# Attention tiles of four heads by 32 queries, with value columns as the moving operand

### What is the reference?

```python
B, T, C, D = 4, 512, 64, 1024        # batches, latents, context rows, width
H, KV, HD = 16, 4, 96                # G = 4 query heads share one key head
hidden = concat([context, latents])  # 64 + 512 = 576 keys
q = (latents @ Wq.T); k = (hidden @ Wk.T); v = (hidden @ Wv.T)
scores = einsum('bkgqd,bksd->bkgqs', q, k) / sqrt(HD)
attn = softmax(scores)
x = x + einsum('bkgqs,bksd->bkgqd', attn, v).reshape(b, 512, H * HD) @ Wo.T
x = x + ffn(layernorm(x))            # fake_quant on x, w_gate, w_up, h, w_down
...
```

### Which lines change?

A score tile holds four heads by 32 queries (every 16th query), so that the heads of a group share the tile's 128 rows; its 576 keys stand as two halves of 288 in two PSUM banks. In the product with the values the chances are the weights (128 columns) and 96 value columns move; the result has queries on partitions. The division by the row sum goes to the eviction of that result, and log(512) is added to the exponent's bias. A VectorE transpose in 32 by 32 blocks turns each step's result for the output projection, whose weight rows the host orders to match. The residual's rows are grouped four to a partition, and the lists of side work and the modelled times are changed with it.

```diff
-HIGH, LOW = 5.0, 5.9
+HIGH, LOW = 2.5, 3.4
+NI = 3
-HEADS = (0, 1, 3, 2)
-LAND, LATE, KEPT, TURN = 6.0, 5.0, 8.0, 6.4
+LAND, LATE, KEPT, TURN = 6.0, 5.0, 8.0, 4.2
 SIDE = (
-    "L20 L21 |", "Q10 |", "Q11 |", "Q12 |", "Q20 |", "Q21 |", ...
+    "L20 L21 |", "Q10 |", "Q11 Q12a |", "Q12b |", "Q20 |", "Q21 |", ...
...
 # engine orders
-            dve.append((t + 2.0, "invert", b, j, k))
+            if k == TT - 1:
+                dve.append((t + 3.0, "invert", b, j))
-            pool += [(t + 2.4, "scaled", b, j, k), (t + LOW, "low", b, j, k)]
+            pool.append((t + LOW, "low", b, j, k))
...
-            if HEADS[j % G] == G - 1:
-                sp.append((t + 0.78, "move_o", b, j // G))
+            dve.append((t + 1.6, "turn_o", b, j))
...
+    def queries(j, t, half):
+        kv, first = j // G, j % G + G * t
+        return q2[0:HD, kv % 2, half, :, :].rearrange("p g (i s) -> p s (g i)", s=4 * TT)[:, first, :]
+    def out_sum(t):
+        return ps_o[:, t * HD:(t + 1) * HD]
...
     def scores(t):
-        return ps_s[t % 2][:, 0:S]
+        return ps_s[t % 2][:].rearrange("p (h c) -> p h c", h=2)[:, :, 0:S // 2]
...
         def turn_p(b, j, t):
-            if t == 0 and head(b, j) >= 2:
-                sp.wait_ge(pv_done, head(b, j) - 1)
+            if head(b, j) >= 2:
+                sp.wait_ge(pv_done, tile(b, j, t) - 2 * TT + 1)
...
         def out_proj(use, part, n):
-            if t == 0 and h == 0:
-                pe.wait_ge(o_lo_s, head(b, (kv + 1) * G))
-                pe.wait_ge(o_moved, (b * KV + kv + 1) * QC * EV)
+            if h == 0:
+                pe.wait_ge(o_turned, head(b, kv * G + t) + 1)
...
         def score_tile(b, j, t):
-            if t == 0:
-                queries_ready(pe, b, kv, g)
+            if j % G == 0 and t == 0:
+                pe.wait_ge(q_moved, (b * KV + kv + 1) * QC * EV)
...
             for i, (l, hl) in enumerate(((qh, 0), (qh, 1), (ql, 0))):
-                nc.tensor.matmul(o[:, 0:T], l, k2[0:HD, hl, kv, 0:T], ...)
-                mm = nc.tensor.matmul(o[:, T:S], l, k2[0:HD, hl, kv, T:S], ...)
+                for c in range(2):
+                    mm = nc.tensor.matmul(o[:, c * 512:c * 512 + S // 2], l,
+                                          k2[0:HD, hl, kv, c * (S // 2):(c + 1) * (S // 2)], ...)
         def pv_tile(b, j, t):
-                for i in range(TT):
-                    pe.wait_ge(p_turned[i], (head(b, j) + 1) * EV)
-            nc.tensor.matmul(o, v_lo[:, row, kv, :], p[:, t, :], start=(t == 0), stop=False)
-            mm = nc.tensor.matmul(o, v_hi[:, row, kv, :], p[:, t, :], start=False, stop=(t == TT))
-            if t < TT:
-                nc.tensor.matmul(o, v_hi[:, t, kv, :], p[:, ST + t, :], start=False, stop=False)
+            pe.wait_ge(p_turned[t], (head(b, j) + 1) * EV)
+            p = pT[:, j % 2, :, t * P:(t + 1) * P]
+            for m in range(ST):
+                row = m if m < TT else TT + b % 2
+                nc.tensor.matmul(out_sum(t), p[:, m, :], v_lo[:, row, kv, :], start=(m == 0), stop=False)
+                nc.tensor.matmul(out_sum(t), p[:, m, :], v_hi[:, row, kv, :], start=False, stop=False)
+            for m in range(TT):
+                mm = nc.tensor.matmul(out_sum(t), p[:, ST + m, :], v_hi[:, m, kv, :], start=False, stop=(m == TT - 1))
+            mm.then_inc(pv_done, 1)
         def out_hi(b, j):
-            nc.scalar.activation(out_rows(j)[0], ps_o[0:HD, :], ACT.Copy, scale=1.0 / P_UP).then_inc(o_hi_s, 1)
+            for t in range(TT):
+                ins = nc.scalar.activation(out_part(t, 0), out_sums(t), ACT.Copy, scale=inverse(b, j, t))
+            ins.then_inc(o_hi_s, 1)
         def row_max(b, j, t):
-            nc.vector.tensor_reduce(neg_max[:, j % 2, t:t + 1], scores(t), AX.X, ALU.max,
-                                    negate=True).then_inc(mx_done, 1)
+            nc.vector.tensor_reduce(top, scores(t), AX.XY, ALU.max, negate=True).then_inc(mx_raw, 1)
+            dve.wait_ge(mx_raw, n + 1)
+            nc.vector.tensor_scalar(top, top, LOG_P_UP, None, ALU.add).then_inc(mx_done, 1)
         def out_lo(b, j):
-            nc.vector.scalar_tensor_tensor(lo, ps_o[0:HD, :], 1.0 / P_UP, hi, ALU.mult, ALU.subtract)
+            for t in range(TT):
+                ins = nc.vector.scalar_tensor_tensor(out_part(t, 1), out_sums(t), inverse(b, j, t), out_part(t, 0),
+                                                     ALU.mult, ALU.subtract)
+        def turn_o(b, j):
+            kv, t = divmod(j, G)
+            dve.wait_ge(o_lo_s, head(b, j) + 1)
+            if head(b, j) >= 2 * G:
+                filled(dve, (b if kv >= 2 else b - 1, ("WO", (kv - 2) % KV, t, 1)))
+            nc.vector.transpose(o2[:, kv % 2, t, :, :].rearrange("p c (i k) -> p c k i", k=TT),
+                                o_nat[:].rearrange("p h c k i -> p (h c) k i")).then_inc(o_turned, 1)
```

More of the change, by code:

```diff
@@ L1 @@
+import math
 from contextlib import ExitStack
@@ L29 @@
 P_UP = 2.0 ** 9
+LOG_P_UP = math.log(P_UP)
 AREA = 186368
@@ L126, in side_work @@
     ahead, rest = [side_items(s // H, part) for part in SIDE[s].split("|")]
-    values = [("PV", *divmod(s - 2, H), t) for t in range(ST)] if 2 <= s < B * H + 2 else []
+    values = [("PV", *divmod(s - 2, H), t) for t in range(TT)] if 2 <= s < B * H + 2 else []
     return ahead, values, rest
@@ L140, in cost @@
     if o[0] == "PV":
-        return (3 if o[3] < TT else 2) * 0.217
+        return (3 * TT + 2) * 0.0425
     if o[0] == "G":
@@ L372, in engine_events @@
             dve.append((t + -0.62, "max", b, j, k))
-            dve.append((t + 2.0, "invert", b, j, k))
+            if k == TT - 1:
+                dve.append((t + 3.0, "invert", b, j))
             act += [(t + 1.4, "exp", b, j, k), (t + HIGH, "high", b, j, k)]
-            pool += [(t + 2.4, "scaled", b, j, k), (t + LOW, "low", b, j, k)]
-            free = END["PV", *divmod(b * H + j - 2, H), TT] + 0.3 if b * H + j >= 2 else 0.0
+            pool.append((t + LOW, "low", b, j, k))
+            free = END["PV", *divmod(b * H + j - 2, H), k] + 0.3 if b * H + j >= 2 else 0.0
             sp.append((max(t + TURN, free), "turn_p", b, j, k))
-        elif o[0] == "PV" and o[3] == TT:
+        elif o[0] == "PV" and o[3] == TT - 1:
             b, j = o[1:3]
@@ L392, in engine_events @@
                 act.append((t + 0.1, "evac", b, u))
-                dve.append((t + 2.2, "evac", b, u))
+                dve.append((t + (0.8 if u == VALUES[-1] else 2.2), "evac", b, u))
             if u[0] == "Q" and u[2] == QC - 1:
@@ L406, in engine_events @@
     e, last = START[B], B - 1
-    values = END["PV", last, H - 1, TT]
+    values = END["PV", last, H - 1, TT - 1]
     sp += [(e - 68.0, "ln_tile", 0), (e - 47.0, "x_transpose", 0), (e - 42.0, "ln_tile", 1), (values + 4.0, "x_transpose", 1),
@@ L433 @@
 ACT_ORDER, DVE_ORDER, POOL_ORDER, SP_ORDER = engine_events()
+HEAD_STEPS = [(what, a[0] * H + a[1]) for _, what, *a in DVE_ORDER if what in ("invert", "out_lo")]
+assert all(HEAD_STEPS.index(("out_lo", h)) < HEAD_STEPS.index(("invert", h + NI)) for h in range(B * H - NI))
 def splits_before(n, slot):
@@ L537, in attention_tensors @@
         ("wo2", [P, 2, 2, HALF], F16),
-        ("o2", [P, 2, 2, QC, T], F16),
-        ("o3", [P, 2, T], F16),
+        ("o2", [P, 2, TT, 2 * QC, P], F16),
+        ("o_nat", [P, 2, QC, TT, 32], F16),
         ("stats", [P, 2, 6], F32),
-        ("small", [P, 48], F32),
+        ("small", [P, 52], F32),
     )
@@ L552, in attention_phase @@
     w_first, w_first_in, x2_out = kept.w_first, kept.w_first_in, kept.x2_out
-    (xc, xh, xnT, wq2, w_in, w_int, w_t, v_hi, v_lo, q2, k2, p_f, p_nat, pT, x_acc, wo2, o2, o3, stats, small) = tensors
+    (xc, xh, xnT, wq2, w_in, w_int, w_t, v_hi, v_lo, q2, k2, p_f, p_nat, pT, x_acc, wo2, o2, o_nat, stats, small) = tensors
     xnT_hi, xnT_lo = xnT[:, 0:KD, :], xnT[:, KD:2 * KD, :]
@@ L561, in attention_phase @@
     var_eps, rstd = small[:, 8:12], small[:, 12:16]
-    sums, inv_sum, neg_max = [small[:, a:a + 8].rearrange("p (j t) -> p j t", j=2) for a in (16, 24, 32)]
-    w_amax, w_inv = small[:, 40:42], small[:, 42:43]
+    sums, inv_sum = [small[:, a:a + NI * TT].rearrange("p (j t) -> p j t", j=NI) for a in (16, 28)]
+    neg_max = small[:, 40:48].rearrange("p (j t) -> p j t", j=2)
+    w_amax, w_inv = small[:, 48:50], small[:, 50:51]
     ps_g, ps_s = kept.ps_g, kept.ps_s
@@ L594, in attention_phase @@
     s_done = sem("s_done")
+    mx_raw = sem("mx_raw")
     mx_done = sem("mx_done")
@@ L597, in attention_phase @@
     p_high = sem("p_high")
-    p_scaled = sem("p_scaled")
     p_low = sem("p_low")
@@ L610, in attention_phase @@
     o_lo_s = sem("o_lo_s")
-    o_moved = sem("o_moved")
+    o_turned = sem("o_turned")
     def bank(use):
@@ L655, in tile, with out_part, out_sums, inverse @@
         return head(b, j) * TT + t
[L657 to L666, removed]
+    def queries(j, t, half):
+        kv, first = j // G, j % G + G * t
```

(90 more changed lines are left out.)

5 lines of the change are left out of this document (removed), and 18 rows, old and new, of the table SIDE.

### What did one profiled run look like?

The page is one execution under the profiler, slowest core; times in us unless marked ns, Lnnn a source line. Parts: engine busy times, 40 slices in busy tenths (PEclk is TensorE's granted clock), DMA queues, the critical chain, the costliest instruction groups (busy, mean ns, idle before and its releaser), DMA issues.

```text
span 1542.4 us, 23732 instructions
## 1 busy us (share of the span) xinstructions
PE 1487.8 (96%) x8007; PEld 752.8 (49%) x8007; DVE 1098.9 (71%) x2017; ACT 636.8 (41%) x1166; POOL 649.7 (42%) x843
## 2 busy tenths in 40 slices
PE   6999989999999999999999999978899999999999
PEld 3545445554444655444465544434444444444444
DVE  6345764666587456768566776763799999999996
ACT  4356554555456554555555555651111111111111
POOL 3178785555578545558755565671000000000000
PEclk9999999999999999999999999999999999999999
DMA  9199999889999985999989999997953333234233
GB/s 273 58 260 229 277 252 194 192 183 237 295 278 231 210 179 132 246 299 250 255 162 221 248 275 277 232 209 215 320 135 86 104 87 99 80 87 112 71 75 100
DMA packets 487663, 297.87 MB, mean 193 GB/s; under 512 B 405853, under 2 KB 444305, under 8 KB 486417
## 3 DMA queue, kind: packets, MB, share of 16 engines
q1 hardware_dynamic: 487569, 296.68, 77.8%
HBM read 143.13 MB, written 46.69 MB: 123 GB/s over the span
## 4 chain that ended last, share of the span: by engine, by line
PE 83%; SPq 7%; DMA 4%; DVE 3%; issue 1%; POOL 1%; ACT 1%; DVEq 0%; ACTq 0%
PE ps_s L1621 18%; PE ps_g L948 12%; PE ps_g L949 12%; PE ps_g L950 12%; PE ps_g L1666 9%; PE ps_s L1045 9%; SPq L819 4%; PE ps_o L1061 4%; PE ps_o L1062 4%; PE ps_o L1064 3%; DMA pT<-p_nat 2%; PE ps_s L1046 1%; SPq L799 1%; PE ps_g L1653 1%; DMA dn_q<-w_t 1%
## 5 line engine op out<-in xcount | busy, mean ns | idle before, releaser
L926 POOL TENSOR_TENSOR p_nat<-p_f,p_nat 128x512 f16<-128x512 f32 x256 | 304.4, 1189 | 106.0 <-ACT p_nat L1162 105.8
L921 POOL TENSOR_SCALAR p_f<-p_f,small 128x576 f32<-128x576 f32 x256 | 208.8, 816 | 286.8 <-DVE small L1284 286.0
L1279 DVE TENSOR_REDUCE small<-ps_s 128x1 f32<-128x576 f32 x256 | 192.2, 751 | 181.1 <-PE ps_s L1046 180.3
L1151 ACT ACTIVATE p_f<-ps_s,small 128x576 f32<-128x576 f32 x256 | 187.9, 734 | 161.6 <-DVE small L1279 157.8
L1162 ACT ACTIVATE p_nat<-p_f 128x576 f16<-128x576 f32 x256 | 173.3, 677 | 146.8 <-POOL p_f L921 80.3
L1621 PE MATMUL ps_s<-w_gu_sb,xT 128*128 128x512 bf16 (+1 forms) x1152 | 226.5, 357 | 5.7 <-DVE g_sb L1758 4.1
L1045 PE MATMUL ps_s<-k,q 96*128 96x512 f16 x768 | 223.5, 380 | 8.0 <-ACT p_f L1151 5.2
L1691 ACT ACTIVATE g_sb<-g_sb,sx 128x512 f32<-128x512 f32 (+1 forms) x128 | 74.5, 582 | 370.8 <-DVE g_sb L1758 328.4
L1606 POOL TENSOR_TENSOR rstd<-var_eps,minus_half 128x1 f32<-128x1 f32 x16 | 8.8, 547 | 419.9 <-DVE var_eps L1713 419.9
L1621 PEld LDWEIGHTS ps_s<-w_gu_sb,xT 128*128 128x128 bf16 x1152 | 112.3, 98 | 117.4 <-DVE g_sb L1758 8.8
L948 PE MATMUL ps_g<-xnT,wq 128*128 128x512 f16 x384 | 146.2, 381 | 3.3 <-DVE wq L1222 2.0
(11 more groups left out here) (124 smaller groups left out, 2490.2 us busy)
## 6 DMA issues: line engine op xcount, KB each, us to landing
w_in<-w_gu SPq DMA_DIRECT2D x40, 512.0 KB, 4.7
wq<-wq_c SPq DMA_DIRECT2D x36, 512.0 KB, 5.1
wo<-wo_c SPq DMA_DIRECT2D x24, 768.0 KB, 5.7
gu_q<-w_t SPq DMA_DIRECT2D x44, 256.0 KB, 4.6
w_in<-w_dn SPq DMA_DIRECT2D x8, 1376.0 KB, 7.0
x_ln<-x SPq DMA_DIRECT2D x17, 512.0 KB, 3.5
x_acc<-x SPq DMA_DIRECT2D x4, 2048.0 KB, 8.9
x<-x_acc SPq DMA_DIRECT2D x8, 1024.0 KB, 8.6
```

Source lines behind the costliest of these rows:

```text
L921: nc.gpsimd.tensor_scalar(f, f, inv_sum[:, j % 2, t:t + 1], P_UP, ALU.mult, ALU.mult).then_inc(p_scaled, 1)
L926: nc.gpsimd.tensor_tensor(h[:, S + C:2 * S], f[:, 0:T], h[:, 0:T], ALU.subtract)
L1151: nc.scalar.activation(p_f[:, tile(b, j, t) % NF, :], scores(t), ACT.Exp, bias=neg_max[:, j % 2, t:t + 1], accum_out=sums[:, j % 2, t:t + ...
L1279: nc.vector.tensor_reduce(neg_max[:, j % 2, t:t + 1], scores(t), AX.X, ALU.max, negate=True).then_inc(mx_done, 1)
```

### How long did it take before?

| What | Before |
|---|---|
| median of 3 runs (lowest, highest) | 1550.12 us (1545.04, 1554.08) |
| profiled execution: time, span | 1544.2 us, 1542.4 us |
| TensorE matmul busy | 1487.8 us (96%), x8007 |
| VectorE busy | 1098.9 us (71%), x2017 |
| ScalarE busy | 636.8 us (41%), x1166 |
| GpSimd busy | 649.7 us (42%), x843 |
| chain that ended last: TensorE, SyncE's queue, DMA, VectorE | 83%, 7%, 4%, 3% |
| stretch 750 to 900 us: TensorE, VectorE busy | 150.00, 99.93 of 150 us |

### Did it help?

Run time went up by 1.4%.

| What | Before | After |
|---|---|---|
| median (lowest, highest) | 1549.82 us (1545.04, 1554.08), 4 runs | 1571.71 us (1570.67, 1574.24), 4 runs |
| ratio to before, 95% interval | | 1.0145 [1.0112, 1.0177] |
| span of the profiled execution | 1542.4 us | 1569.6 us |
| TensorE busy; idle (span less busy) | 1487.8; 54.6 us | 1473.8; 95.8 us |
| mean granted clock; work lost to it, (1 - clock) x span | 0.994; 9 us | 0.977; 36 us |

What follows compares the result with a forecast made beforehand. TensorE's matmuls were taken to bound the attention (205.89 of 210 us). From 1549.82 us, 42 us saved in the value product and some 3 in the scores, less 8 us, gave 1513 us, between 1498 and 1552.

Steps and rivals of the forecast that it cites:

- 45 us less of matmul work: Attention matmuls: the product with the values saves 42 us over 64 heads, the scores some 3 us more.
- A matmul costs about its columns, with its weight load hidden: Attention on TensorE: weight loads hide at least once behind 30 ns; 96-column matmuls take about 0.043 us each.
- The opposite mechanism: Product with the values: weight loads of about 0.07 us hold matmuls, kernel about 1605 us; chance of slower 0.16.
- VectorE's added work: VectorE over the attention: transpose, small subtractions and additions against fewer inversions, some 90 us; almost four fifths busy, under TensorE.
- The four small subtractions: VectorE, per head: four small subtractions replace one of 675 ns, about 0.3 us more.
- I take 8 us off the gain: Attention: 8 us allowed for row maxima queuing behind longer VectorE work and DMA queues feeding transposes in less time.
- The DMA queues: Attention: at a share of 0.99, they must feed the same transposes in less time; within the 8 us allowance.
- the queue on VectorE that the forecast named: VectorE in the attention: row maxima queue behind longer work; within the 8 us allowance.

### Why was the prediction wrong?

The forecast was 1513 us, for 45 us less of matmul work and 8 us lost to other engines; measured were 1571.7 us, 1.45% over before. The matmul work fell by about 41 us; the losses were about 68 us.

- **A matmul costs about its columns, with its weight load hidden: right.** A 96-column matmul with a weight load of its own takes 42.5 ns from start to start, for a forecast of 43, and six of 288 columns take the 0.74 us that were said. At full clock the matmuls of the whole kernel went from 1478.5 to 1437.7 us, by the mean clock. The opposite mechanism that was named, matmuls held by a weight load of 0.07 us each, did not occur, though each load shows 98 ns; no run shows the 0.07 us. The kernel is slower for another reason. The Trainium skill, page "TensorE: Matmul & The Clock Gate", section "Back-to-back issue gap", gives N/2.4 + 2.5 ns as an isolated gap, by which 96 columns would take an estimated 42.5 ns, and about 81 ns at 128 columns for a sustained stream with weight loads; here streams of 14 such matmuls and more run at the first, and the measurement decides.
- **VectorE's added work, forecast at 90 us: too small.** It is 144 us (1098.9 to 1243.2). The transpose was put at 1.0 us from one that writes side by side; it writes at a stride of four elements and takes 1.91 us, and 0.98 us with contiguous writes. The four small subtractions cover 0.98 us a head (63.0 us in all), as was meant. This is not the main cause: with 85 us of that transpose taken away the kernel still took 1560.9 us, and the kernel before, with 102 us of VectorE work added that nobody waits for, took 1554.3 us.
- **The step that failed is "I take 8 us off the gain".** It took the attention as bound by matmuls before and after, and put all that other engines would take from the gain at 8 us; waits and the clock took about 68. The kernel before was just short of a second bound, with the DMA engines at a share of 0.99 from 330 to 540 us, and the matmuls' gain went into waits: idle time of TensorE rose by 41 us, and the clock, which fell to 1.2 GHz after waits of some 4 us, cost 27 us more.
- **A new wait wasn't in the forecast.** A tile of four heads needs all three query chunks of a group (128 of its 384 query channels each) and the DMA that gathers the fourth head's queries before the group's first tile. Before, the first tile needed one chunk: in the third batch, the row maximum of the second group's first tile started at 623.9 us, 4.5 us ahead of the end of the third chunk's eviction. After, TensorE waited 15.8 us for moved queries. With the fourth head's queries held at zero and never moved, the kernel took 1545.8 us, 26 us less than with the move: 14 us less idle time, and 11 us less busy time for the same matmuls at a mean clock of 0.988 for 0.977. Up to some 10 us of the 26 may be a shift between runs, as three edits of VectorE's work and one of the engines' order each gained as much.
- **The DMA queues were named, with a share of 0.99, and mis-sized.** With faster matmuls the same transposes and reloads are due in less time. With most of the reloads of query and output weights left out, the changed kernel gained 35 us and the kernel before 14, so this bound costs the change some 21 us more than it cost the kernel before, or some 11 with that shift. It shows at several places: the move of queries issued up to 10.9 us after they were ready, waits of 9.5 us in all for transposed tokens, and part of the 27.2 us of waits for the exponential. Of these, 8.8 us follow a part of ScalarE's work that waited for a transpose to land, and 4.7 us a row maximum behind a transfer that VectorE waited for; 7.6 us follow row maxima that no transfer held, the queue on VectorE that the forecast named.
- **The waits together account for it.** Without the query move, with most of the reloads left out, without the addition behind the row maximum and with a sixth of the transpose, the kernel took 1499.3 us, 37 us under the kernel before with the same reloads left out (1535.9 us), with TensorE's idle time back at 51.6 us and its mean clock at 0.994. The single gains (26, 35, 10 and 10 us) add to 81 us and give 74 together, so the division among them is rougher than their sum.

So the main cause: the matmuls' 41 us came, and TensorE, ahead of its supplies, lost them by 41 us more of idle time and 27 us more at the low clock behind it. It waited above all for what the one queue of DMA issues delivers: the newly required query move (26 us with it taken away) and the transposes and tokens behind the reloads (35 us, where the kernel before gained 14). VectorE's row maxima have a smaller part. Not tried: the same tiles with the move issued on another engine's queue or further ahead, so how much of the 26 us is the new requirement and how much SyncE's late issue stays open. Nor was the kernel before run without its query move, or the changed kernel a second time beside the later runs.

### What carries over to other kernels?

Where TensorE covers 98% of a stretch and the DMA engines are at a share of 0.99 in it, a cut of matmul time need not be the gain: ask which wait comes up next, and add the clock that falls behind it (here 41 us of idle time came with 27 us at the low clock). Look at what a new tile shape requires to be ready at its first use, in chunks, moves and places in an in-order queue; that lead is lost before any engine is busier. To test a gain that did not come, take away the suspected waits one by one and then all at once, and cut the same in the kernel before, since it may gain too.

### What did the runs show of the hardware?

- A VectorE transpose of 128x768 f16 takes 975 ns with side by side writes and 1914 ns where it writes at a stride of four elements (8 bytes). The transpose of the weights reads at such a stride and writes side by side, and takes 1341 ns for 1024 columns. The Trainium skill, page "Vector Engine (DVE) Microarchitecture Reference", section "3.8 The reshape front-end and per-opcode configuration", has the transpose sustain one element per cycle and lane; no run here shows the cycle, but the strided one moves half as many elements in a time as the contiguous one.
- Weight loads whose columns stand 16 elements apart (the score tiles' queries) show 146 ns, those of side by side columns 98 ns; behind 288 columns the longer load cost nothing: 0.123 us from start to start, and 0.122 us for matmuls of 288 columns in the kernel before with loads of 98 ns.
- VectorE's busy time has no single price. In the changed kernel 85, 55 and 40 us less of it each came with 10 us less time; in the kernel before, 102 us more came with 5 us more.
- Issuing the DMA transpose of a tile of chances from SyncE held its queue for 1.24 us at least, 1.55 us in the median and 6.10 us at most; a query weight load took 0.48 us in the median.
